# Node numbers as f32 columns in PSUM, and a third group of gathered rows added on TensorE

## The diff under test

The 128 node numbers are also written once, as f32, into free columns of the PSUM bank `pdx`, and in the steps the comparison reads them from there, each broadcast over the 14 chunks, in place of the bf16 table in SBUF; the first item's comparison in the setup stays as it was. `SUMMED` holds group 3 alone: the gathered rows of group 2 are added by two products with the identity per item on TensorE, and its add on VectorE goes, in the steps and in the drain.

```diff
--- before.py
+++ after.py
@@ -33,7 +33,7 @@
 EP = G * EG
 CW = CH + CH % 2
 GROUPS = [(0, 4), (4, 4), (8, 2), (10, 4)]
-SUMMED = (2, 3)
+SUMMED = (3,)
 HALVES = [(0, 8), (8, CH - 8)]
 LAST = -(-(E - (G - 1) * EG) // P)
 LAST_GROUPS = [(c0, min(n, LAST - c0)) for c0, n in GROUPS if c0 < LAST]
@@ -192,7 +192,7 @@
         pnd = ps("pnd", [P, 512])
 
         pdx = ps("pdx", [P, 512])
-        att_ps, exp_ps = pdx[:, 0:D], pdx[:, 256:256 + CH * H]
+        att_ps, node_ps, exp_ps = pdx[:, 0:D], pdx[:, D:D + P], pdx[:, 256:256 + CH * H]
         ch_lt, ch_vt = pch[:, 0:P], pch[:, P:P + CH * H]
 
         ch_sh = pch[:, 0:CH * 2 * H].rearrange("p (c k) -> p c k", k=2 * H)
@@ -1160,6 +1160,7 @@
                     V.tensor_scalar(w_fc[:], w_fc[:], ln2[:], None, ALU.mult).then_inc(scaled, 1)
                     dve.wait_ge(tables, 1)
                     V.tensor_scalar(att_ps, att_b[:], 1.0 - SLOPE, None, ALU.mult).then_inc(att_scaled, 1)
+                    V.tensor_copy(node_ps, iota_w[:, 0:P]).then_inc(att_scaled, 1)
                 if b == ALL_BATCHES - 4:
                     dve.wait_ge(xq_loaded[0], 16)
                     V.bn_stats(xq_st[:], xq[:, 0]).then_inc(v_xst, 1)
@@ -1184,7 +1185,7 @@
             V.tensor_tensor(xres[:], xv[:], xrw[:, 0, 0], ALU.subtract).then_inc(v_xres, 1)
             dve.wait_ge(a_xmid, 1)
             V.tensor_tensor(xrw[:, 0, 2], xres[:], xrw[:, 0, 1], ALU.subtract).then_inc(v_xlow, 1)
-            dve.wait_ge(att_scaled, 1)
+            dve.wait_ge(att_scaled, 2)
 
             def add_xl(w, j, q, groups):
 
@@ -1251,8 +1252,8 @@
                     times_att(w, 1, groups)
                 if p:
                     dve.wait_ge(a_dl, done(w, 0))
-                    V.tensor_tensor(m16[:, j], dl[:, n].unsqueeze(1).broadcast_to([P, P, CW]), node_no[:],
-                                    ALU.is_equal).then_inc(v_m, 1)
+                    V.tensor_tensor(m16[:, j, :, 0:CH], dl[:, n, 0:CH].unsqueeze(1).broadcast_to([P, P, CH]),
+                                    node_ps.unsqueeze(2).broadcast_to([P, P, CH]), ALU.is_equal).then_inc(v_m, 1)
                 if c:
                     dve.wait_ge(pe_agg, done(w, 3))
                     dve.wait_ge(v_tmp, done(w, 3))
@@ -1295,7 +1296,6 @@
                     dve.wait_ge(pe_xm, done(w, 0))
                     V.scalar_tensor_tensor(xv[:], xm_ps, xq_rs[:], b_lr[:, D:2 * D], ALU.mult, ALU.add).then_inc(v_xv, 1)
                 if a:
-                    add_xl(w, j, 2, groups)
                     leaky(w, 2, groups)
                 if c:
                     dve.wait_ge(v_st, done(w, 3))
@@ -1496,7 +1496,6 @@
                 last_values(2)
                 leaky(n, 1, LAST_GROUPS)
                 low_parts(2)
-                add_xl(n, 0, 2, LAST_GROUPS)
                 times_att(n, 1, LAST_GROUPS)
                 leaky(n, 2, LAST_GROUPS)
                 maxima(2)
```

## The computation

```python
h  = layer_norm(x, ln1_w)
xl = (h @ lin_l_w.T + lin_l_b).reshape(n, heads, c)
xr = (h @ lin_r_w.T + lin_r_b).reshape(n, heads, c)
e  = (edge_attr @ lin_edge_w.T).reshape(-1, heads, c)
z  = leaky_relu(xl[src] + xr[dst] + e, 0.2)
logits = einsum('ehc,hc->eh', z, att)
m   = segment_max(logits, dst)
num = exp(logits - m[dst])
alpha = num / segment_sum(num, dst)[dst]
x = x + segment_sum(xl[src] * alpha[..., None], dst).reshape(n, d) + attn_bias
h2 = layer_norm(x, ln2_w)
x = x + relu(h2 @ fc_w.T) @ proj_w.T
return layer_norm(x_input + x)
```

## Where the time went without the edit

| what | value |
|---|---|
| median of 3 runs | 2054.02 us |
| profiled execution, its own time | 2050.17 us |
| its span | 2048.4 us |
| PE busy | 1895.7 us, 93% |
| DVE busy | 1896.8 us, 93% |
| ACT busy | 1545.3 us, 75% |
| POOL busy | 1501.2 us, 73% |
| chain that ended last | POOL 67%, issue 24%, DVE 4%, PE 3% |

### Profiler output for the unedited kernel

The page is one execution under the profiler, slowest core; times in us unless marked ns, Lnnn a source line. Parts: engine busy times, 40 slices in busy tenths (PEclk is TensorE's granted clock), DMA queues, the critical chain, the costliest instruction groups (busy, mean ns, idle before and its releaser), DMA issues.

```text
span 2048.4 us, 64659 instructions
## 1 busy us (share of the span) xinstructions
PE 1895.7 (93%) x20500; PEld 1815.9 (89%) x20500; DVE 1896.8 (93%) x5722; ACT 1545.3 (75%) x3813; POOL 1501.2 (73%) x1594
## 2 busy tenths in 40 slices
PE   7799999999999999999999999999999999999998
PEld 6689998988988999989889889889988999899887
DVE  8799999999999999999999999999999999999997
ACT  5577777777777777777777777777777777777776
POOL 5577777777777777777777777777777777777772
PEclk9999999999999999999999999999999999999999
DMA  8444444443434344334444444444433344443430
GB/s 246 152 121 123 121 121 122 122 122 121 121 122 121 122 122 121 112 116 121 122 122 122 122 121 122 121 122 122 122 116 113 120 122 122 122 122 121 122 118 25
DMA packets 155978, 250.66 MB, mean 122 GB/s; under 512 B 51696, under 2 KB 116336, under 8 KB 155936
## 3 DMA queue, kind: packets, MB, share of 16 engines
q1 hardware_dynamic: 105920, 147.62, 23.6%
q0 software_dynamic: 50016, 102.53, 17.1%
HBM read 236.18 MB, written 13.83 MB: 122 GB/s over the span
## 4 chain that ended last, share of the span: by engine, by line
POOL 67%; issue 24%; DVE 4%; PE 3%; ACT 1%; DMA 1%; SPq 0%; POOLq 0%; DVEq 0%; ACTq 0%
POOL gx L529 67%; PE pz L616 1%; DVE pf L1122 0%; DVE pst L1145 0%; DMA px<-x_in 0%; DVE lg L1212 0%; PE pz L625 0%; PE pag L790 0%; DVE zl L1206 0%; PE pag L639 0%; PE pz L618 0%; DVE pmv L1134 0%; DVE zl L1199 0%; DVE pz L1193 0%; PE pz L747 0%
## 5 line engine op out<-in xcount | busy, mean ns | idle before, releaser
L529 POOL DMA_INDIRECT gx<-xl_tab,edg x1549 | 1471.6, 950 | 488.2 <-issue 471.7
L616 PE MATMUL pz<-w_e,ea 128*128 128x128 f32 x3126 | 557.0, 283 | 28.5 <-DMA gx<-xl_tab,edg 25.8
L616 PEld LDWEIGHTS pz<-w_e,ea 128*128 128x128 f32 x3126 | 440.7, 192 | 47.4 <-issue 47.1
L977 ACT ACTIVATE m<-m 128x1792 f32<-128x1792 bf16 x111 | 396.5, 3572 | 0.0
L921 ACT ACTIVATE zr<-pz 128x512 f32<-128x512 f32 (+1 forms) x447 | 241.4, 540 | 190.6 <-DVE pz L1193 106.1
L639 PE MATMUL pag<-msg,m 128*128 128x136 f32 x3052 | 372.8, 279 | 0.0
L639 PEld LDWEIGHTS pag<-msg,m 128*128 128x128 f32 x3052 | 361.3, 190 | 0.0
L618 PE MATMUL pz<-gx,ident 128*128 128x128 f32 x1792 | 347.2, 275 | 0.0
L625 PE MATMUL pz<-xrw,mt 128*128 128x128 bf16 x4689 | 336.4, 220 | 0.0
L1199 DVE SCALAR_TENSOR_TENSOR zl<-pz,zr 128x512 f32<-128x512 f32 (+1 forms) x447 | 274.6, 614 | 55.5 <-ACT zr L921 55.5
L625 PEld LDWEIGHTS pz<-xrw,mt 128*128 128x128 bf16 x4689 | 301.9, 98 | 5.5
(11 more groups left out here) (257 smaller groups left out, 3052.4 us busy)
## 6 DMA issues: line engine op xcount, KB each, us to landing
ea<-ea_t_in SPq DMA_DIRECT2D x112, 896.0 KB
gx<-xl_tab,edg POOLq DMA_INDIRECT x1549
xq<-x_in SPq DMA_DIRECT2D x112, 64.0 KB
xw<-x_in SPq DMA_DIRECT2D x112, 64.0 KB
out_rows<-ob SPq DMA_DIRECT2D x112, 64.0 KB
px<-x_in SPq DMA_DIRECT2D x33, 192.0 KB, 3.6
xl_tab<-pf SPq DMA_DIRECT2D x33, 192.0 KB, 3.0
drow<-dst_row_in SPq DMA_DIRECT2D x112, 56.0 KB
```

Source lines behind the costliest of these rows:

```text
L529: pool.indirect_dma_start(out=gx[:, j, c, :], out_offset=None, in_=rows, in_offset=bass.IndirectOffsetOnAxis(ap=edg[:, j, 0, c:c + 1], axi ...
L616: pe.matmul(pz[:, q % 2, k], ea[:, (j - 1) % 2, (c0 + k) * P:(c0 + k + 1) * P], w_e[:], start=k == 0, stop=False)
L977: nc.scalar.activation(m32[:, (j - 1) % UN], m16[:, (j - 1) % UN].rearrange("p n c -> p c n")[:, 0:CH], ACT.Copy).then_inc(a_m32, 1)
```

## On the chip

New time over old: 1.0041, so close to no change.

The changed kernel took 2060.2 us (median of 13 runs, 2055.76 to 2069.87), the kernel before 2053.73 us (2051.04 to 2055.77). The ratio is 1.0041, with a 95% interval of 1.0029 to 1.0052: slower by 0.4%, 6.5 us. The profiled execution took 2055.76 us against 2050.17 us, 5.6 us more, and lies at the fast end of the new kernel's spread.

What follows compares the result with a forecast made beforehand. The prediction took GpSimd's gathers, 17.5 us per item, as the bound; VectorE's 0.49 us and TensorE's at most 0.78 us more fit beneath, setup gains a copy, drain loses an add: 2055 us, range 2049 to 2074.

Steps and rivals of the forecast that it cites:

- likeliest case: Whole kernel: no change, within 0.2% of the time before, 2055 us; chance 0.56.
- The kernel is paced by the gathers, 17.5 us an item: GpSimd, where the change acts: gathers issue every 1.25 us, fourteen per item, 17.5 us, and wait only for their own issue.
- The comparison will take 2.01 us like the message product, 0.92 us more: VectorE: with one f32 operand in PSUM the comparison loses its 1086 ns rate and nears the message product's 2010 ns.
- On TensorE two f32 products are added, 0.39 us each at most: TensorE: the two added products cost at most 0.78 us per item, against 1.1 us idle.
- Part of the later xv falls on TensorE's carry product, and is absorbed where it waits for the logits: TensorE: xv's delay partly reaches the carry product and disappears in the existing wait for the logits, 0.4 us an item.
- Both loads fit under the gathers' 17.5 us, so the sum on the path is about zero: VectorE at 16.8 of 17.5 us and TensorE's added 0.78 us within 1.1 us idle leave the path about unchanged.
- The change leaves the gathers alone: GpSimd: the gathers stay as before, one each 1.25 us, 17.5 us for an item's fourteen.
- The case named for the other side: VectorE and TensorE waits can't be squeezed; their loop exceeds fourteen gathers by about 0.2 us an item, 2076 us; slower: 0.37.

## Review

### Why the prediction missed its likeliest case, and where its range still held

The forecast was 2055 us and most likely no change, with a range of 2049 to 2074 us. The range held the time, 2060.2 us, but the kernel became slower by 0.41% (0.29 to 0.52%), which was given a chance of 0.37 only.

The main cause is the comparison. With its node numbers as f32, each broadcast over the 14 chunks, it takes 2010 ns in place of 1086, and in the changed kernel it lies on the loop that runs from the comparison over TensorE's flip and the third group's products to ScalarE's relu and back to VectorE. With the comparison from PSUM alone the kernel took 2104.75 us, 52 us more than before, at 17.94 us an item. In the whole change the products for the third group shorten the loop again, to 17.49 us, against 17.12 us before. With one of 14 gathers an item left out the kernel before fell by 38 us to 2014.9 us and the changed one stayed at 2058.28 us: before, the gathers were the pace and the engines had 0.37 us an item in hand; after, they have nothing in hand.

Point by point:

- The kernel is paced by the gathers, 17.5 us an item: right for the kernel before, as the run with 13 gathers shows. It was not true of the start. The engines began 32 gathers behind, and made that up to 23 at 17.12 us an item.
- The comparison will take 2.01 us like the message product, 0.92 us more: right, 2010 ns were measured. The step rested on another operation with one operand in PSUM. The same f32 numbers, broadcast in the same way but read from SBUF, gave 2020 ns, so the place in PSUM is not what costs; the type or the broadcast is. The Trainium skill states in "VectorE: DVE Perf Modes", section "What auto-detection actually checks", that a two-source operation takes the double rate if every tensor has 16 bits and a step of one element. These durations agree, and the new operand fails both conditions.
- On TensorE two f32 products are added, 0.39 us each at most: TensorE's busy time grew by 43.7 us, 0.39 us an item for both, half of the bound. On the loop they stand for the add that went: with the fast comparison and the products the loop took 17.10 us an item, with the fast comparison and the add 17.12.
- "Part of the later xv falls on TensorE's carry product, and is absorbed where it waits for the logits": hardly. Between 500 and 1500 us the wait for the logits fell from 0.40 to 0.33 us an item, and a new wait of the carry product for xv took 0.17 us an item.
- "Both loads fit under the gathers' 17.5 us, so the sum on the path is about zero": this is the step that failed. It set each engine's busy time against the gathers' period, 16.8 of 17.5 us for VectorE, and took the rest as room. VectorE's work did grow nearly as forecast, by 0.47 us an item against 0.49. But the loop's own period before was 17.12 us with 16.23 us of VectorE busy, and its waits for ScalarE, 0.45 us for the relu and 0.29 us for the copy of xv in an early item, were still 0.42 and 0.29 us in the changed kernel. The room was 0.37 us an item and the change used all of it. The steady pace did stay the same, 17.49 us. What was lost is the catching up: from the last gather to the end it took 51.4 us in place of 37.8, 13.6 us more.
- "The change leaves the gathers alone": wrong, and to the kernel's good. In the kernel before, a gather that started inside the comparison was held, up to 1.6 us in place of 0.94; gathers over 1.0 us cost 9.1 us in all. With one operand in PSUM it was 0.3 us, and the last gather ended 8.0 us earlier. With the slow comparison's f32 numbers read from SBUF instead, a gather was held in every item and the kernel took 2150.47 us, so it is the two operands in SBUF that hold a gather, and not the fast rate. The two effects give 13.6 - 8.0 = 5.6 us, the difference of the two profiled spans. That the time came so near to the forecast is in part luck: a loss and a gain that were both left out offset each other, and the loop came out no longer than 14 gathers; 0.1 us an item more would have cost, by an estimate over 111 items, some 11 us.
- The case named for the other side was a loop of xv, carry, logits and sums that is longer than 14 gathers by 0.2 us an item, 2076 us. Engines that wait on each other are the mechanism that came, but mainly over the comparison, the flip and the relu, and with another size: the loop came out just as long as 14 gathers.

The products alone, with the fast comparison from SBUF, made the kernel slower by more than the whole change did: 2071.31 us. The engines then follow the gathers at a distance at which 100 gathers start early enough inside the comparison to be held; the gathers over 1.0 us cost 28.7 us in all. So neither half is of use alone here: the PSUM operand pays with the comparison's rate for free gathers, and the products need the gathers free.

Left open is the new kernel's wider spread, 2055.76 to 2069.87 us against 2051.04 to 2055.77 before. A loop without anything in hand can't make up a disturbance, for example a held gather; that would explain it, but it was not tried, and no trace of a run near 2069 us was taken. With one of 14 gathers left out the changed kernel stayed between 2056.82 and 2061.63 us in ten runs; that points to the gathers, whose pace equals the loop's, as the source of the slower runs, and does not prove it. Left open too is whether the f32 type or the broadcast slows the comparison.

### What to carry to other kernels

Where one queue paces a pipeline, read the other engines' own period in a stretch in which they are not held by it, such as the start, where they catch up; span minus busy time overstates the room. Ask too how far behind the pacing queue they are when it ends, since that distance is paid in full. For an operation of VectorE that runs beside gathers from GpSimd, count its SBUF operands as well as its duration. And when an operand changes its type, its place and the way it is repeated at once, vary them one at a time to see which one costs.

### What the runs showed of the hardware

A gather issued on GpSimd that starts inside a VectorE comparison with both operands in SBUF ends no earlier than 0.81 us after the comparison does: started 0.30 us into a comparison of 1.09 us it took 1.61 us, 0.84 us into it 1.06 us, and 0.94 us into one of 2.02 us 1.90 us. All 315 gathers that took over 1.0 us in this way, in the four kernels with such a comparison, ended 0.81 to 0.83 us after the comparison: the kernel before, the same with 13 gathers an item, the changed kernel with the fast comparison, and the changed kernel with f32 numbers in SBUF. A gather that had started 0.41 us before the comparison kept its 0.94 us, and the comparison its 1.08 us (they started at 1011.56 and 1011.97 us in the changed kernel with the fast comparison). With one operand in PSUM none of the 133 gathers that started inside the comparison of the changed kernel took over 0.96 us.

The Trainium skill states in "SBUF — State Buffer", section "Who interferes with whom", that an instruction of VectorE with two SBUF inputs contends with one of GpSimd that reads SBUF, and that the order of issue decides which one blocks. The traces agree where the gather starts second; where the comparison started second it was not slowed, as the 1.08 us above show. The same section also says that `tensor_tensor` was not seen to stall DMAs; the indirect gathers here, 1.61 us in place of 0.94, were held by one, and the measurement decides.
